# A DLRM tower on one core: pair interactions as plain float32 matmuls of 64 rows instead of a split into high and low parts

## What was changed

The weights are stored once as plain float32 in k_sb, 128 units of 128 columns, with a unit's first tile in rows 0 to 63 and its second in rows 64 to 127. They are loaded once, in 16 pieces. A tile is one float32 matmul of 64 rows straight against emb_t; the two tiles of a unit lie on the two row halves of the array and write two PSUM banks. All splitting of weights and embeddings on ScalarE, VectorE and GpSimd, and the stream of weights, are gone. The loop over parts is written out, and one list ORDER gives the order of TensorE and ScalarE; GpSimd issues gathers in plain order, each block behind the transposition that frees its buffer. The sums, the products, the transpositions and the layers are as they were.

```diff
-F32, F32R, I32 = mybir.dt.float32, mybir.dt.float32r, mybir.dt.int32
+F32, I32 = mybir.dt.float32, mybir.dt.int32
...
-    UNITS += [((_c, m, 0), (_c, m, 1)) for m in range(_c)]
+    UNITS += [((_c, 0, m), (_c, 1, m)) for m in range(_c)]
     if _c % 2 == 0:
-        UNITS.append(((_c, _c, 1), (_c + 1, _c + 1, 1)))
-TILES = [tile for unit in UNITS for tile in unit]
...
-PIECE = 4
-PIECES = NU // PIECE
-KEPT = 4
-STREAMED = PIECES - KEPT
-VECTOR_PIECES_FIRST, VECTOR_PIECES = 20, 10
-NE, NP, NTB, NM, NR, NK = 8, 8, 3, 4, 2, 4
+K_UNITS = 8
+PIECES = NU // K_UNITS
+NE, NP, NTB = 8, 8, 3
...
-        q_split = sb("q_split", [P, NM, 2, PB], F32R)
-        k_raw = sb("k_raw", [P, NR, PIECE * 2 * P])
-        k_hi = sb("k_hi", [P, KEPT + NK, PIECE * 2 * P], F32R)
-        k_lo = sb("k_lo", [P, KEPT + NK, PIECE * 2 * P], F32R)
+        k_sb = sb("k_sb", [P, NU, P])
...
-            engine.tensor_tensor(k_lo[:, at, :], k_raw[:, n % NR, :], k_hi[:, at, :].bitcast(F32),
-                                 ALU.subtract).then_inc(k_lo_vector if n < vector_pieces(part) else k_lo_pool, 1)
...
-            steps = [(NU * part + freed_at(part, f // 2) + 2 * (f % 2) + GATHER_LATE * (part == 1 and f // 2 < NE), gather_field, part, f)
-                     for part in range(PARTS) for f in range(FIELDS)]
-            steps += [(NU * part + SPLIT_AT[n] + 2, split_piece, part, n)
-                      for part in range(PARTS) for n in range(vector_pieces(part), STREAMED)]
-            for _, step, part, n in sorted(steps, key=lambda s: s[0]):
-                step(part, n)
+            for part in range(PARTS):
+                for f in range(FIELDS):
+                    c, jj = divmod(f, 2)
+                    if jj == 0:
+                        wait(pool, transposed, BLOCKS * part + c - NE + 1)
...
-                    wait_for_k_lo(sp, part, n - NR)
-                    for half in range(2):
-                        sp.dma_start(k_raw[64 * half:64 * half + 64, n % NR, :], source(KEPT + n)).then_inc(k_in[n % NR], 16)
...
+            for k in range(PIECES):
+                sp.dma_start(k_sb[:, k * K_UNITS:(k + 1) * K_UNITS, :].rearrange("p u n -> p (u n)"),
+                             kern[:, k * K_UNITS * P:(k + 1) * K_UNITS * P]).then_inc(k_in[k], 16)
...
-                nc.scalar.copy(k_hi[:, KEPT + n % NK, :], k_raw[:, n % NR, :]).then_inc(k_hi_ready, 1)
...
-                wait(act, transposed, part, BLOCKS, c + 1)
-                wait(act, prod_ready, part, NU, LAST_USE[c] + 1 - NU)
+                act.wait_ge(transposed, BLOCKS * part + c + 1)
+                wait(act, prod_ready, NU * (part - 1) + FINAL_USE[c] + 1)
                 nc.scalar.copy(emb_t[:, c, :], side_ps[:]).then_inc(emb_ready, 1)
...
-                for jj in range(2):
-                    rows = slice(EMB * jj, EMB * jj + EMB)
-                    nc.scalar.copy(q_split[rows, c % NM, jj, :], emb_t[rows, c, :]).then_inc(q_hi_ready, 1)
...
-                    rows, others = (slice(EMB * x, EMB * x + EMB) for x in (jj, 1 - jj))
-                    nc.vector.tensor_tensor(q_split[others, c % NM, jj, :], emb_t[rows, c, :],
-                                            q_split[rows, c % NM, jj, :].bitcast(F32), ALU.subtract).then_inc(q_lo_ready, 1)
...
+                for u in range(NU):
+                    at = NU * part + u
+                    (_, _, m), (_, _, m2) = UNITS[u]
+                    dve.wait_ge(t_ready, at + 1)
+                    if at % SUM_UNITS == 0:
+                        wait(dve, summed, (at - NP) // SUM_UNITS + 1)
+                    p = emb_t[:, m:m + 1, :].broadcast_to([P, 2, PB]) if m == m2 else emb_t[:, m:m + 2, :]
+                    nc.vector.tensor_tensor(prod[:, at % NP], t_ps[:, at % NTB], p, ALU.mult).then_inc(prod_ready, 1)
...
-                k = u // PIECE
-                if u % PIECE == 0 and k >= KEPT:
-                    wait_for_k_lo(pe, part, k - KEPT)
-                if u == 0 and isinstance(part, int):
-                    pe.wait_ge(kept_lo_ready, KEPT)
-                at = k if k < KEPT else KEPT + (k - KEPT) % NK
-                newest = max(c for c, _, _ in UNITS[u])
-                if u == FIRST_USE[newest]:
-                    wait(pe, q_lo_ready, part, FIELDS, 2 * newest + 2)
-                wait(pe, prod_ready, part, NU, u - NTB + 1 if u >= NTB else max(range(u, NU, NTB)) + 1 - NU)
-                for n, (c, m, jj) in enumerate(UNITS[u]):
-                    cols = slice((u % PIECE * 2 + n) * P, (u % PIECE * 2 + n + 1) * P)
-                    for half, kk in enumerate((k_hi, k_lo)):
-                        last = nc.tensor.matmul(t_ps[:, u % NTB, n, :], kk[:, at, cols], q_split[:, c % NM, jj, :],
-                                                start=half == 0, stop=half == 1)
-                last.then_inc(t_ready, 1)
+                at = NU * part + u
+                if part == 0 and u % K_UNITS == 0:
+                    pe.wait_ge(k_in[u // K_UNITS], 16)
+                if u in FIRST_USE:
+                    pe.wait_ge(emb_ready, BLOCKS * part + newest(u) + 1)
+                wait(pe, prod_ready, at - NTB + 1)
+                for n, (c, half, _) in enumerate(UNITS[u]):
+                    rows = slice(EMB * half, EMB * half + EMB)
+                    done = nc.tensor.matmul(t_ps[:, at % NTB, n, :], k_sb[rows, u, :], emb_t[rows, c, :], start=True, stop=True)
+                done.then_inc(t_ready, 1)
...
+            for what, part, n in ORDER:
+                if in_side(what, part):
+                    wait_for_side(what, part, n)
+                run[what](part, n)
...
+    kern = np.zeros((2, EMB, NU, 2, EMB), L0_rec_kernel.dtype)
...
+    for u, unit in enumerate(UNITS):
+        for n, (c, half, m) in enumerate(unit):
+            for parity in range(2):
+                if c != m:
+                    p = pair[2 * m + parity, 2 * c + half]
+                    kern[half, :, u, parity, :] = L0_rec_kernel[:, p, :]
+                elif parity != half:
+                    p = pair[2 * c, 2 * c + 1]
+                    kern[half, :, u, parity, :] = L0_rec_kernel[:, p, :] if half else L0_rec_kernel[:, p, :].T
```

More of the change, by code:

```diff
@@ L41, with newest @@
 for _c in range(BLOCKS):
-    UNITS += [((_c, m, 0), (_c, m, 1)) for m in range(_c)]
+    UNITS += [((_c, 0, m), (_c, 1, m)) for m in range(_c)]
     if _c % 2 == 0:
-        UNITS.append(((_c, _c, 1), (_c + 1, _c + 1, 1)))
-TILES = [tile for unit in UNITS for tile in unit]
[L46 to L49, removed]
+        UNITS.append(((_c, 1, _c), (_c + 1, 0, _c + 1)))
+NU = len(UNITS)
+NT = 2 * NU
+def newest(u):
+    return max(c for c, _, _ in UNITS[u])
+FIRST_USE = [min(u for u in range(NU) if newest(u) == c or (c < newest(u) and any(c in (a, m) for a, _, m in UNITS[u])))
+             for c in range(BLOCKS)]
+FINAL_USE = [max(u for u in range(NU) if any(c in (a, m) for a, _, m in UNITS[u])) for c in range(BLOCKS)]
 COLS = 4
@@ L99 @@
[L99 to L118, removed]
@@ L121, in before_in_side @@
[L121 to L135, removed]
+DENSE_ROWS = []
+for _u in range(NU):
+    if UNITS[_u][0][0] == UNITS[_u][0][2]:
+        DENSE_ROWS += [pij_row(2 * _u, 1), pij_row(2 * _u + 1, 0)]
@@ new lines, with after_sums @@
+TRANSPOSE, FOLD, LAYER1, LAYER2, LAYER3, PRODUCT, SUMS = range(7)
+SUMS_AT = [SUM_UNITS * (s + 1) + SUM_LAG - 1 for s in range(NS)]
+def after_sums(at):
+    return at - (at - SUM_LAG) % SUM_UNITS
+TRANSPOSE_FIRST = [-1, 0, 2, 4] + [FIRST_USE[c] - min(2 * c - 6, 8) for c in range(4, BLOCKS)]
+TRANSPOSE_OTHER = [after_sums(3 * c - 9 if c < 4 else FIRST_USE[c] - 8) for c in range(BLOCKS)]
+FOLD_AT = (-1, 0, 2, 4, 8)
+LAYER1_AT = [NU + after_sums(u) for u in (8, 14, 20, 26)]
+LAYER2_AT = [NU + after_sums(u) for u in (32, 38)]
@@ new lines, with tensor_order @@
+LAYER3_AT = NU + after_sums(44)
+def tensor_order():
+    steps = [(at, FOLD, FOLD, 0, n) for n, at in enumerate(FOLD_AT)]
+    for part in range(PARTS):
+        base = NU * part
+        steps += [(base + at, TRANSPOSE, TRANSPOSE, part, c)
+                  for c, at in enumerate(TRANSPOSE_OTHER if part else TRANSPOSE_FIRST)]
+        steps += [(base + at, LAYER1, LAYER1, part, m) for m, at in enumerate(LAYER1_AT)]
+        steps += [(base + at, LAYER2, LAYER2, part, m) for m, at in enumerate(LAYER2_AT)]
+        steps += [(base + LAYER3_AT, LAYER3, LAYER3, part, 0)]
+        steps += [(base + u, PRODUCT, PRODUCT, part, u) for u in range(NU)]
+        steps += [(base + at, SUMS, SUMS, part, s) for s, at in enumerate(SUMS_AT)]
+    return [x[2:] for x in sorted(steps, key=lambda x: x[:2])]
@@ L138, in dlrm_program, with in_side @@
+ORDER = tensor_order()
+def in_side(what, part):
+    return what in (TRANSPOSE, FOLD, LAYER3) or (what in (LAYER1, LAYER2) and part < PARTS - 1)
+SIDE = [x for x in ORDER if in_side(x[0], x[1])]
 def dlrm_program(nc, ids, tables, kern, w_ext, dense_t, w1, b1, w2, b2, w3, b0, out):
@@ L180, in mlp_bank @@
         def mlp_bank(part, what, n):
```

(178 more changed lines are left out.)

51 lines of the change are left out of this document (14 added, 37 removed).

## What the kernel has to compute

```python
def _L0_rec_ref(feat_emb, kernel, W, b):
    rows, cols = np.triu_indices(num_fields, k=1)
    p = feat_emb[:, rows, :]
    q = feat_emb[:, cols, :]
    pij = jnp.einsum('bpe,dpe,bpd->bp', p, kernel, q)
    return pij @ W.T + b
e = jnp.stack([tbl_0[ids[:, 0]], ..., tbl_31[ids[:, 31]]], axis=1)
z = _L0_rec_ref(e, L0_rec_kernel, L0_rec_W, L0_rec_b)        # 2048 x 256
h = jnp.concatenate([z, dense_ctx], axis=1)                   # 2048 x 272
h = jnp.maximum(h @ W_top1 + b_top1, 0.0)                     # 512 wide
h = jnp.maximum(h @ W_top2 + b_top2, 0.0)                     # 256 wide
y = h @ W_top3
```

## Where the time went without the edit

| | us |
|---|---|
| time, median of 3 (lowest to highest) | 995.26 (993.14 to 998.07) |
| profiled execution, its span | 994.5 |
| PE busy | 896.9 (90%) |
| DVE busy | 749.0 (75%) |
| POOL busy | 663.1 (67%) |
| ACT busy | 262.5 (26%) |
| PE busy in 0:50, 50:100, 100:150 | 21.0, 36.8, 45.5 |
| PE busy in 300:400, 400:500 | 97.4, 88.4 |

### Its profile

One profiled execution on the slowest core, in us unless ns is written; L12 is line 12 of the kernel. 1 busy time (PEld: TensorE's weight loads), 2 busy tenths in 40 slices (PEclk: granted clock), 3 DMA queues, 4 the chain that ended last, 5 costly groups with the idle time before them and its releaser, 6 DMA issues.

```text
span 994.5 us, 13810 instructions
## 1 busy us (share of the span) xinstructions
PE 896.9 (90%) x4648; PEld 504.2 (51%) x4648; DVE 749.0 (75%) x698; ACT 262.5 (26%) x362; POOL 663.1 (67%) x580
## 2 busy tenths in 40 slices
PE   0768899994999999599999999899989999999998
PEld 0334555552555555255555555455555555555543
DVE  1436899983798878388879878788879878888870
ACT  2322232321143322132223232122223322232201
POOL 6777777778777777867777777867777770334300
PEclk9988999997999999799999999999999999999999
DMA  9222344432323432333432333243432432333200
GB/s 220 47 67 49 69 106 109 108 67 64 97 62 86 94 80 58 82 94 99 98 80 48 90 89 89 69 110 91 104 82 47 91 89 65 87 88 102 65 1 0
DMA packets 38983, 80.62 MB, mean 81 GB/s; under 512 B 14736, under 2 KB 15264, under 8 KB 38912
## 3 DMA queue, kind: packets, MB, share of 16 engines
q1 hardware_dynamic: 20624, 61.09, 24.6%
q0 software_dynamic: 16384, 16.81, 8.5%
q10 hardware_dynamic: 1904, 1.78, 0.8%
HBM read 79.63 MB, written 0.01 MB: 80 GB/s over the span
## 4 chain that ended last, share of the span: by engine, by line
PE 42%; POOL 35%; issue 14%; DVE 4%; DMA 3%; ACT 1%; DVEq 0%; SPq 0%; ACTq 0%; POOLq 0%
POOL gathered L284 31%; PE t_ps L532 23%; PE acc_ps L544 11%; POOL k_lo L254 4%; DMA k_raw<-kern 3%; PE side_ps L556 3%; DVE prod L455 3%; PE side_ps L563 1%; PE t_ps L556 1%; PE side_ps L496 1%; DVE q_split L444 1%; PE t_ps L563 1%; DMA ids_sb<-ids 0%; DVEq L229 0%; SPq L324 0%
## 5 line engine op out<-in xcount | busy, mean ns | idle before, releaser
L455 DVE TENSOR_TENSOR prod<-t_ps,emb_t 128x1024 f32<-128x1024 f32 x512 | 600.1, 1219 | 160.5 <-PE t_ps L532 153.9
L284 POOL DMA_INDIRECT gathered<-tbl,ids_sb x512 | 514.7, 1005 | 156.9 <-issue 150.4
L532 PE MATMUL t_ps<-q_split,k_hi 128*128 128x512 f32 x1024 | 437.9, 428 | 37.7 <-DVE prod L455 19.9
L532 PE MATMUL t_ps<-q_split,k_lo 128*128 128x512 f32 x1024 | 408.3, 399 | 0.0
L532 PEld LDWEIGHTS t_ps<-q_split,k_hi 128*128 128x128 f32 x1024 | 196.0, 191 | 199.5 <-DVE prod L455 89.6
L544 PE MATMUL acc_ps<-prod,selector 128*32 128x512 f32 x2048 | 250.3, 607 | 5.7 <-ACT pij L388 4.4
L254 POOL TENSOR_TENSOR k_lo<-k_raw,k_hi 128x1024 fp32r<-128x1024 f32 x62 | 147.8, 2396 | 125.5 <-ACT k_hi L366 125.2
L532 PEld LDWEIGHTS t_ps<-q_split,k_lo 128*128 128x128 f32 x1024 | 196.5, 192 | 39.4 <-issue 4.3
L366 ACT CAST k_hi<-k_raw 128x1024 fp32r<-128x1024 f32 x112 | 117.6, 1050 | 370.3 <-DMA k_raw<-kern 211.8
L544 PEld LDWEIGHTS acc_ps<-prod,selector 128*32 128x32 f32 x2048 | 54.0, 110 | 131.5 <-issue 103.7
L444 DVE TENSOR_TENSOR q_split<-emb_t,q_split 64x512 fp32r<-64x512 f32 x128 | 90.6, 708 | 37.4 <-ACT q_split L380 33.7
(11 more groups left out here) (30 smaller groups left out, 75.7 us busy)
## 6 DMA issues: line engine op xcount, KB each, us to landing
k_raw<-kern SPq DMA_DIRECT2D x224, 256.0 KB
gathered<-tbl,ids_sb POOLq DMA_INDIRECT x512
prod<-kern SPq DMA_DIRECT2D x8, 256.0 KB, 10.3
pij<-dense_t ACTq DMA_DIRECT2D x64, 2.0 KB
h_sb<-w_ext ACTq DMA_DIRECT2D x2, 256.0 KB, 5.7
h_sb<-w ACTq DMA_DIRECT2D x2, 256.0 KB, 7.3
w_sb<-w ACTq DMA_DIRECT2D x1, 512.0 KB, 18.9
ids_sb<-ids SPq DMA_DIRECT2D x1, 256.0 KB, 4.3
```

The source lines that it names most:

```text
L284: nc.gpsimd.indirect_dma_start(out=gathered[:, c % NE, bt, jj * EMB:(jj + 1) * EMB], out_offset=None, in_=tables[f], in_offset=bass.Indire ...
L455: nc.vector.tensor_tensor(prod[:, u % NP], t_ps[:, u % NTB], p, ALU.mult).then_inc(prod_ready, 1)
L532: last = nc.tensor.matmul(t_ps[:, u % NTB, n, :], kk[:, at, cols], q_split[:, c % NM, jj, :], start=half == 0, stop=half == 1)
```

## A guess before measuring

The prediction took TensorE to bound the kernel from part 1 on, with part 0 dependent on the gathers. It summed part 0, three later parts and the end, 257 + 3 x 214 + 27 = 926 us, range 885 to 990 us.

## On the chip

The edit saved 8.5% of the run time.

The kernel after takes 910.85 us (median of 4, 910.76 to 910.87) against 994.2 us for the kernel before, measured beside it: a ratio of 0.9155, 95% interval 0.9135 to 0.9174. The forecast was 926 us with a range of 885 to 990 us.

A forecast was written before the change was run, and what follows sets the result against it.

The forecast's parts named there:

- TensorE bounds the kernel from part 1 on: Kernel before, parts 1 to 3: TensorE sets the pace, and a part takes 230 us.
- 14 us of them waits for split weights: Kernel before, each part: about 14 us of TensorE waits, mostly for split weights, which the change removes.
- Two row halves run side by side like the four column groups of the sums: Interaction matmuls: a unit's two tiles take 0.87 us side by side, against 1.74 us one after the other.
- the other case: Interaction matmuls: row halves do not overlap, a unit costs 1.74 us, a part some 100 us more, the kernel about 1,310 us.
- A part becomes 214 us: Kernel after, each part behind part 0: 32 x (3.7 + 1.9) + 31 + 4 of remaining waits, about 214 us.
- Part 0 ends near 257 us instead of 278: Part 0: gathers limit it until near block 7, then TensorE at some 1.5 us a unit; ends near 257 us, before 278.
- The end stays 27 us: Behind the last sum: the end of the kernel stays 27 us.
- four units cost 3.89 us before: Kernel before, interaction: four units cost 3.89 us, with 1.9 us of sums; 32 such groups are about 185 us.

## Looking back

### Why the prediction was right, and where it was off

The main cause of the gain: GpSimd had to subtract 62 weight pieces between gathers. It works in order, gathers and subtractions filled its time up to the last gather, and the pieces came late for TensorE. With only these subtractions left out, the kernel before took 946 us against 997 us measured beside it, 51 us less and 60% of the 84 us gained. The rest, step by step: loads, casts and VectorE's subtractions of weights left out as well, 936 us; with the embeddings' splits gone, the work in the new order and the loop written out, but still float32r, 927 us; with float32 on two row halves, 911 us. The loop alone was worth at most 2 to 3 us of this. Next to the main cause, the clock takes part: TensorE's busy time fell by 13 us with the subtractions gone (896.9 to 884.2 us) for the same matmuls, and its mean granted clock over the kernel went from 0.97 to 0.99.

- *TensorE bounds the kernel from part 1 on, and a part takes 230 us, 14 us of them waits for split weights.* The length and the 14 us held for the two middle parts: without GpSimd's subtractions they took 216 us. That TensorE bound them did not hold. In both of them GpSimd's gathers, subtractions and waits for a cast filled all of the 230 us, and it waited less than 1 us for TensorE. Nor did the 14 us hold for the last part: there all gathers were out at 819 us, before its first subtraction at 842 us, and leaving the subtractions out gave back 1 us.
- *Two row halves run side by side like the four column groups of the sums.* Held: a unit took 0.91 us, and 1.77 us with both tiles on one half, where the kernel took 1347 us. The price that the forecast put on the other case, 1,310 us, was near.
- *A part becomes 214 us: four units at 3.7 us, sums at 1.9 us, 31 us of layers and transpositions, 4 us of waits.* It took 211 us. Four units took 3.63 us and the sums 1.85 us, 32 x 0.12 = 4 us less, and TensorE stood idle for 3.4 us of a part.
- *Part 0 ends near 257 us instead of 278, set by the gathers and from block 7 on by TensorE, with 1.5 us a unit.* It came to 250.5 us, the term that was furthest off, by 6.5 us. TensorE waited for its last gather at 66.5 us, for block 5 counted from 0, and not up to block 7. From the first unit of block 7 at 98.8 us to the first unit of part 1 at 251.5 us, 104 units took 1.47 us each with sums and transpositions, close to the 1.5 us. The 278 us of the kernel before was a wrong reading: it took the last part for as long as the others. The first unit of part 1 began at 291 us before and at 251.5 us after, so part 0 gained 40 us where the forecast had 21. Of the 41 us up to the first layer of part 0, 19.6 us came from GpSimd's subtractions, 9.6 us from the rest of the stream of weights, 8.2 us from the embeddings' splits and the new order, and 3.5 us from the form of the matmul.
- *The end stays 27 us.* It was 25.6 us before and 25.7 us after; the forecast put it too high by 1.3 us against its own rows.

The terms add up: 6.5 + 3 x 3 + 1.3 = 17 us, which is the span forecast, 926 us, less the 909 us of the profiled execution. The forecast was near because it added up what TensorE would need in the kernel after, and there TensorE does set the pace. Its picture of the kernel before, with 278 us and three parts alike, did not enter that sum; the gain by stages that it implies, 21 us and 3 x 16 us, was not what was measured.

One reading in the forecast was only partly true: that four units cost 3.89 us before. They cost this only behind work of another shape on the array. With float32r matmuls put into the new kernel, 49 of 96 groups took 3.65 us, next to the 3.63 us of the new form. So the form of the matmul, with everything else as in the new kernel, was worth 16 us, where 3.89 against 3.63 us for all 128 groups would have given 33.

### What to carry to other kernels

An engine whose page says two thirds busy can still set the pace. GpSimd's 67% left out the 0.3 us between two gathers and came from a span whose last part has few gathers; in a middle part its own work took some 210 of 230 us, and nearly all the rest went in waits for a cast. Since it works in order, a short urgent piece stands behind a run of long-term work: in one place 2.4 us of subtraction behind 14 gathers of 1.25 us each. Look for it in what the engine itself waits for, stage by stage (next to nothing from the supposed bottleneck is the sign), and in the timeline ahead of the bottleneck's waits, and try leaving out that engine's share alone. A float32 matmul that uses half of the rows costs no more than two float32r matmuls only if its neighbour runs on the other half: here 0.91 us a unit against 1.77 us on one half, and 0.91 to 0.97 us in float32r.

### What the runs showed of the hardware

- Work behind a change of shape on the array took about 0.2 us more: 16 float32r matmuls of 128 by 128 took 3.65 us behind work of the same shape and 3.89 us behind matmuls of 128 by 32. The 64-row float32 matmuls took 3.63 us behind either shape. Layers of 8 records took 3.43 us behind float32r units and 3.63 to 3.70 us in the new order, where they stand behind sums or a wait.
- After a wait TensorE can run at the lower clock. In the kernel before it idled from 398.35 to 404.39 us, and the stretch from 404 to 408 us had a mean granted clock of 0.54, close to the lower level of 1.2 GHz (0.5 of 2.4), after 6 us of idling:

```profile
404.00:408.00 4.00, 3.61 (x8) 2.51 (x8) 0.00 (x0) 0.00 (x0) 3.54 (x3) 0.54 0.54 141
```

  Its matmuls start 0.43 us apart instead of 0.23 us, so this wait cost more than its own length. Without GpSimd's subtractions the mean granted clock of the kernel was 0.99, with them 0.97.
- GpSimd subtracts a piece of 128x1024 in 2.40 us and VectorE in 1.22 us. The Trainium skill, GPSIMD Engine Reference, section 4.1 Engine selection, puts two-input elementwise work on GpSimd at about half the speed of VectorE; the trace agrees, with 1.97.
- A gather took GpSimd 1005 ns on the mean in the kernel before, 1010 ns with GpSimd's own subtractions left out, 973 ns with the whole stream of weights left out, and 944 ns in the kernel after, where the embeddings' splits are gone too. So GpSimd's own subtractions are not what lengthens it; which of the other engines' work does was not tried. Between gathers with nothing in between the usual distance was 1.25 us in all of these.
